# Four graph layers on one core: second-layer logits kept in two PSUM banks, and every engine's round reordered

## What was changed

The logits of the second layer get two PSUM banks, two graphs in each. VectorE adds in place in PSUM, ScalarE writes 0.2 times the sum to `pT` (`leaky_part`, a new call), and VectorE takes the maximum of the bank and `pT`. The buffer `q` goes. Every engine's list for the round is put in another order and the PSUM banks are shared out anew; with that many waits for banks move too. TensorE's last two attention products (`front_att` 2 and 3) stand in the next round, behind the first W1 product and `late_ak`. In the first rounds W1 is loaded ahead of W2, its high and low part are both made by VectorE, and several preparations of weights move later or earlier.

```diff
+        BANK = {"u": (1, 4, 3, 0), "y": (1, 7), "s": (0, 1), "d": (1,), "c2": (4, 2), "h1": (6, 7),
+                "wh": (3, 4, 5, 6), "b1": (2, 7), "att": (5, 6), "h2": (7, 2), "p2": (4, 5, 6, 7),
...
+        def logits(b):
+            return bank("b1", b)[:, 0:2 * C].rearrange("p (g c) -> p g c", g=2)
...
             def front_logits(r, b):
                 for g in (2 * b, 2 * b + 1):
-                    dve.scalar_tensor_tensor(q[:, g, :], bank("b1")[:, g * C:(g + 1) * C], wh12[:, g, 1:2], pen[:, g, :],
-                                             ALU.add, ALU.add).then_inc(S["q_ready"], 1)
+                    row = logits(b)[:, g % 2, :]
+                    dve.scalar_tensor_tensor(row, row, wh12[:, g, 1:2], pen[:, g, :], ALU.add, ALU.add).then_inc(S["q_ready"], 1)
             def front_leaky(r, b):
-                dve.wait_ge(S["q_ready"], r.front(2 * b + 2))
-                dve.scalar_tensor_tensor(pT[:, s, :], q[:, s, :], SLOPE, q[:, s, :], ALU.mult,
-                                         ALU.max).then_inc(S["lz"], 2)
+                dve.wait_ge(S["qs_ready"], r.front(2 * b + 2))
+                dve.tensor_tensor(pT[:, 2 * b:2 * b + 2, :], logits(b), pT[:, 2 * b:2 * b + 2, :],
+                                  ALU.max).then_inc(S["lz"], 2)
...
+            def leaky_part(r, b):
+                act.wait_ge(S["q_ready"], r.front(2 * b + 2))
+                scaled(pT[:, 2 * b:2 * b + 2, :], logits(b), SLOPE).then_inc(S["qs_ready"], 2)
...
+            def w1_parts():
+                dve.wait_ge(S["w1_loaded"], 16)
+                dve.tensor_copy(w1s[0][:], raw_w1).then_inc(S["w1_hi"], 1)
+                dve.wait_ge(S["w1_hi"], 1)
                 dve.tensor_tensor(w1s[1][:], raw_w1, w1s[0][:], ALU.subtract).then_inc(S["w1_ready"], 1)
```

More of the change, by code:

```diff
@@ L74, in gnn_stack @@
     PAIRS = G // 2
-    FIRST_STEADY = 5
-    LAST_SHIFT = 3
+    FIRST_STEADY = 6
+    LAST_SHIFT = 4
     ATT = wqkT.shape[1] // 2
@@ L223, in gnn_stack @@
         S = {n: sem(n) for n in names}
[L225 to L228, removed]
+        BANK = {"u": (1, 4, 3, 0), "y": (1, 7), "s": (0, 1), "d": (1,), "c2": (4, 2), "h1": (6, 7),
+                "wh": (3, 4, 5, 6), "b1": (2, 7), "att": (5, 6), "h2": (7, 2), "p2": (4, 5, 6, 7),
+                "p10": (7, 6, 7, 0), "b2": (4,), "z": (0, 1, 2, 3), "ap": (2, 3, 4, 5), "az": (2, 0),
+                "h3": (5, 6), "vqk": (1, 3, 4, 2), "ak": (7,), "row": (6,), "turn": (1,)}
         def bank(name, k=0):
@@ L292, in load_x @@
             def load_x(r):
-                wait(sp, S["h0_ready"], r.front(G))
-                if not r.steady and r.i in (0, 1, 2, 3,):
-                    wait(sp, S["xb_ready"], r.front(G))
+                wait(sp, S["xb_ready"], r.front(G))
+                if not r.steady and r.i == 0:
+                    wait(sp, S["h0_ready"], r.front(G))
                 sp.dma_start(x_in[:], group(x, r.i + 1)).then_inc(S["x_loaded"], 16)
@@ L302, in hand_adj @@
             def hand_adj(r):
-                wait(sp, S["ak_ready"], r.late(G))
+                if not r.steady and r.i in (GROUPS - 2, GROUPS - 1, GROUPS,):
+                    wait(sp, S["ak_ready"], r.late(G))
                 sp.dma_start(adj_l[:], adj_m[:]).then_inc(S["adj_l_loaded"], 16)
@@ L313, in body @@
                 if r.has_next:
-                    load_x(r)
+                    load_adj(r)
+                if past.has_tail:
+                    store(past)
                 if past.has_mid:
                     hand_adj(past)
+                if r.has_next:
+                    load_x(r)
                 if past.has_front:
                     load_mask(past)
[L319 to L322, removed]
             def opening(r):
@@ L385, in second_rows, with bias_rows @@
             def second_rows(r):
[L386 to L390, removed]
+                pe.wait_ge(S["x1_ready"], r.front(G))
+                spread_rows(ps[:, 2, :], raw_rows[:, 2 * D:4 * D]).then_inc(S["aw_spread"], 1)
+            def bias_rows(r):
+                pe.wait_ge(S["hT_hi"], r.front(2))
+                spread_rows(ps[:, 7, 0:D], raw_bk).then_inc(S["aw_spread"], 1)
+                spread_rows(ps[:, 7, D:2 * D], raw_bv).then_inc(S["aw_spread"], 1)
             def next_s(r, b):
@@ L395, in next_s @@
                 elif b == 1:
-                    if not r.steady and r.i == 0:
-                        wait(pe, S["x1_ready"], r.front(2))
+                    wait(pe, S["vqk_copied"], r.late(1))
                 for g in (2 * b, 2 * b + 1):
@@ L413, in next_y @@
             def next_y(r, c):
[L414 to L417, removed]
+                if c == 1:
+                    wait(pe, S["lz"], r.front(G))
                 pe.wait_ge(S["gt_ready"], r.next(G))
@@ L427, in front_w1 @@
                     pe.wait_ge(S["w1_ready"], 1)
[L428 to L434, removed]
+                if hc == 0:
+                    if not r.steady and r.i in (0, 1,):
+                        wait(pe, S["yT_lo"], r.front(2))
                 pe.wait_ge(S["yT_copied"], r.front(G))
@@ L441, in late_h3 @@
                 if b == 0:
-                    wait(pe, S["p2_copied"], r.mid(3))
+                    wait(pe, S["p2_copied"], r.mid(2))
+                elif b == 1:
+                    wait(pe, S["p10_copied"], r.mid(2))
                 transposes(S["h3_ready"], r.late, "h3", S["h3T_ready"], b)
             def mid_h2(r, b):
+                if b == 0:
+                    wait(pe, S["qak_ready"], r.tail(G))
                 transposes(S["h2_ready"], r.mid, "h2", S["h2T_ready"], b)
@@ L449, in front_h1 @@
                 if b == 0:
-                    wait(pe, S["z1_ready"], r.mid(1))
-                elif b == 1:
-                    wait(pe, S["z1_ready"], r.mid(3))
+                    wait(pe, S["h3T_lo"], r.late(G))
                 transposes(S["h1_ready"], r.front, "h1", S["h1T_ready"], b)
@@ L465, in mid_p2 @@
                     pe.wait_ge(S["weights_lo"], 4)
[L466 to L470, removed]
+                    pe.wait_ge(S["cols_ready"], 4)
+                if g == 2:
+                    wait(pe, S["wex_ready"], r.tail(G))
+                elif g == 3:
+                    wait(pe, S["p10_copied"], r.mid(1))
                 pe.wait_ge(S["h2T_copied"], r.mid(2 * (g // 2) + 2))
@@ L478, in mid_p10 @@
                     pe.wait_ge(S["weights_lo"], 4)
-                    pe.wait_ge(S["cols_ready"], 5)
-                if g == 1:
-                    wait(pe, S["p2_copied"], r.mid(2))
+                    pe.wait_ge(S["cols_ready"], 4)
+                if g == 0:
+                    wait(pe, S["h2T_lo"], r.mid(2))
+                elif g == 1:
+                    wait(pe, S["p2_copied"], r.mid(3))
                 elif g == 2:
-                    wait(pe, S["zb_ready"], r.mid(G))
-                elif g == 3:
-                    wait(pe, S["p10_copied"], r.mid(3))
+                    wait(pe, S["p2_copied"], r.mid(G))
                 pe.wait_ge(S["h2T_copied"], r.mid(2 * (g // 2) + 2))
@@ L491, in mid_b2 @@
             def mid_b2(r):
-                if not r.steady and (r.i in (1, 2,) or r.i == GROUPS):
-                    wait(pe, S["p10_copied"], r.mid(1))
+                wait(pe, S["p2_copied"], r.mid(1))
                 pe.wait_ge(S["sij_ready"], r.mid(G))
@@ L505, in front_w2 @@
                     pe.wait_ge(S["w2_ready"], 3)
[L506 to L511, removed]
+                if g == 0:
+                    wait(pe, S["hT_ready"], r.front(G))
                 pe.wait_ge(S["hT_hi"], r.front(G))
@@ L527, in mid_ap @@
                 if g == 0:
[L528 to L532, removed]
+                    wait(pe, S["x1_ready"], r.front(G))
                 elif g == 3:
-                    wait(pe, S["h3T_lo"], r.late(2))
+                    if not r.steady and r.i == GROUPS:
+                        wait(pe, S["h3T_lo"], r.late(2))
                 pe.wait_ge(S["al_ready"], r.mid(G))
@@ L546, in late_vqk @@
                 elif g == 1:
-                    wait(pe, S["z1_ready"], r.mid(G))
+                    wait(pe, S["wh_kept"], r.front(1))
                 elif g == 2:
-                    wait(pe, S["q_ready"], r.front(G))
-                    if not r.steady and r.i in (GROUPS, GROUPS + 1,):
-                        wait(pe, S["h3T_lo"], r.late(G))
+                    wait(pe, S["wh_kept"], r.front(2))
+                elif g == 3:
+                    if not r.steady and r.i == GROUPS - 1:
+                        wait(pe, S["lz"], r.front(2))
+                    if not r.steady and r.i == GROUPS:
+                        wait(pe, S["vb_ready"], r.mid(2))
                 pe.wait_ge(S["h3T_copied"], r.late(2 * (g // 2) + 2))
@@ L564, in mid_az @@
             def mid_az(r, g):
-                if g == 0:
-                    wait(pe, S["z1_ready"], r.mid(2))
+                if g == 2:
+                    if not r.steady and r.i == GROUPS:
```

(162 more changed lines are left out.)

228 lines of the change are left out of this document (77 added, 151 removed).

## The program it belongs to

```python
# x: [128, 128, 256], adj: [128, 128, 128]
# layer 0: hypergraph convolution twice (W1: 256->512, ReLU, layer norm, W2: 512->256)
H = (adj != 0); w = adj[:, 0, :]
m = Be[:, :, None] * einsum('nce,nch->neh', H, x @ W.T)      # Be = 1 / column count of H
out = Dn[:, :, None] * einsum('nce,neh->nch', H, m) + b       # Dn = 1 / (H w)
# layer 1: graph attention
Wh = h @ W; e = leaky_relu(Wh @ a[:256] + (Wh @ a[256:]).T, 0.2)
att = softmax(where(adj > 0.5, e, -9e15), axis=1); y = elu(att @ Wh)
# layer 2: T = rows of adj * exp(leaky_relu(sj + si + ab, 0.2)) divided by their sums
y = relu(X @ Wk0 + (T X) @ Wk1 + (T T X) @ Wk2 + biases)
# layer 3
q, k = split(x @ Wqk.T); v = x @ Wv.T
y = softmax(sum((q @ k.T / 8) * adj, axis=-1), axis=1) * v
```

## Baseline

| | before |
|---|---|
| time, median of 3 | 1477.46 us |
| time of the profiled execution | 1478.2 us |
| its span in the trace | 1476.2 us |
| PE (TensorE matmul) busy | 1409.3 us, 95% |
| PEld (weight load) busy | 1268.5 us, 86% |
| DVE (VectorE) busy | 1155.9 us, 78% |
| ACT (ScalarE) busy | 1125.7 us, 76% |
| POOL (GpSimd) busy | 963.6 us, 65% |
| mean granted TensorE clock | 0.986 |
| share of PE in the chain that ended last | 82% |

### Its profile

One profiled execution on the slowest core, in us unless ns is written; L12 is line 12 of the kernel. 1 busy time (PEld: TensorE's weight loads), 2 busy tenths in 40 slices (PEclk: granted clock), 3 DMA queues, 4 the chain that ended last, 5 costly groups with the idle time before them and its releaser, 6 DMA issues.

```text
span 1476.2 us, 32698 instructions
## 1 busy us (share of the span) xinstructions
PE 1409.3 (95%) x8920; PEld 1268.5 (86%) x8920; DVE 1155.9 (78%) x4237; ACT 1125.7 (76%) x2538; POOL 963.6 (65%) x974
## 2 busy tenths in 40 slices
PE   7799999999999999999999999999999999999985
PEld 5688989888988888988988988988898988898875
DVE  5777787888787888787888787888788788878663
ACT  4467877877877887778887788887787787787765
POOL 4556666766766766766766766676766676766634
PEclk9799999999999999999999999999999999999998
DMA  3010011111011111111111101111101111101001
GB/s 122 22 37 22 23 51 51 49 36 45 27 44 50 50 36 43 37 34 50 50 43 36 50 21 50 50 43 36 50 21 50 50 44 34 50 23 48 29 29 50
DMA packets 75374, 62.06 MB, mean 42 GB/s; under 512 B 3013, under 2 KB 70985, under 8 KB 75338
## 3 DMA queue, kind: packets, MB, share of 16 engines
q1 hardware_dynamic: 75338, 61.63, 13.3%
HBM read 36.45 MB, written 16.78 MB: 36 GB/s over the span
## 4 chain that ended last, share of the span: by engine, by line
PE 82%; DVE 8%; issue 7%; ACT 1%; DMA 0%; DVEq 0%; POOL 0%; POOLq 0%; ACTq 0%; SPq 0%
PE ps L352 36%; PE ps L337 20%; PE ps L356 18%; PE ps L459 6%; DVE q L1503 2%; PE ps L405 2%; DVE p L1495 1%; DVE qmax L1515 1%; DVE pT L1531 1%; DVE yT_lo L1248 1%; DVE pT L1509 1%; DVE stats L1339 0%; DVE rz L1526 0%; PE ps L619 0%; DMA x_in<-in_x 0%
## 5 line engine op out<-in xcount | busy, mean ns | idle before, releaser
L782 ACT ACTIVATE p<-ps,rs 128x512 f32<-128x512 f32 (+1 forms) x256 | 148.1, 592 | 122.4 <-PE ps L356 93.9
L1126 POOL TENSOR_TENSOR x3n<-p,x 128x512 f32<-128x512 f32 x64 | 82.1, 1282 | 195.3 <-ACT p L859 144.3
L1066 POOL TENSOR_TENSOR rs<-var_e,neg_half 128x4 f32<-128x4 f32 x160 | 165.2, 1032 | 25.6 <-POOL var_e L1064 5.8
L1086 POOL TENSOR_TENSOR hT_lo<-hT,hT_hi 128x512 fp32r<-128x512 f32 x126 | 161.8, 1303 | 22.1 <-ACT hT_hi L801 22.1
L352 PE MATMUL ps<-wl_hi,h2T_hi 128*128 128x258 f32 (+1 forms) x512 | 149.0, 372 | 1.2 <-DVE h2T_lo L1252 0.8
L891 ACT ACTIVATE h<-x,nmean 128x256 f32<-128x256 f32 x256 | 116.4, 504 | 23.5 <-DVE nmean L1358 23.4
L352 PE MATMUL ps<-wl_lo,h2T_hi 128*128 128x258 f32 (+1 forms) x512 | 132.4, 340 | 0.0
L337 PE MATMUL ps<-p,alT 128*128 128x256 f32 (+1 forms) x512 | 131.8, 380 | 0.0
L356 PE MATMUL ps<-wl_hi,h2T_lo 128*128 128x258 f32 (+1 forms) x512 | 131.7, 339 | 0.0
L459 PE MATMUL ps<-ident,h 128*128 128x128 f32 x768 | 112.3, 275 | 6.1 <-ACT h L891 5.1
L1339 DVE BATCH_NORM_STATS2 stats<-x 128x6 f32<-128x256 f32 x256 | 109.1, 426 | 6.7
(11 more groups left out here) (178 smaller groups left out, 4522.7 us busy)
## 6 DMA issues: line engine op xcount, KB each, us to landing
x_in<-in_x SPq DMA_DIRECT2D x32, 512.0 KB, 4.1
out_x<-x SPq DMA_DIRECT2D x32, 512.0 KB, 3.1
adj_f<-in_adjT SPq DMA_DIRECT2D x32, 256.0 KB, 2.8
adj_m<-in_adjT SPq DMA_DIRECT2D x32, 256.0 KB, 2.8
adj_l<-adj_m SPq DMA_DIRECT2D x32, 256.0 KB, 2.3
vqk<-in_l_wk SPq DMA_DIRECT2D x3, 256.0 KB, 5.2
x<-in_w2T SPq DMA_DIRECT2D x1, 512.0 KB, 6.0
x<-in_w1T SPq DMA_DIRECT2D x1, 512.0 KB, 6.8
```

Of the source, the lines that this page charges most:

```text
L782: return act.activation(dst, src, ACT.Copy, scale=scale)
L1066: pool.tensor_tensor(rs[:, layer, :], var_e[:, layer, :], neg_half[:], ALU.pow).then_inc(done, G)
L1086: pool.tensor_tensor(hTs[1][:, hc, :], hT[:, hc, :], hTs[0][:, hc, :], ALU.subtract).then_inc(S["hT_lo"], 1)
```

## Timing with the edit

The edit hardly moved the run time (-0.2%).

The kernel after takes 1473.59 us (median of 13 runs, 1472.96 to 1474.93), the kernel before 1476.6 us (13 runs). The ratio is 0.998, 95% interval 0.9972 to 0.9989. The change wins 3 us, a sixth of the 18 forecast.

What follows compares the result with a forecast made beforehand. The prediction took TensorE to bound the kernel, with only its idle time to win. Its sum was 1477.5 - 18 (the attention-weights wait) - 0.5 (the opening) = 1459 us, range 1447 to 1477 us.

Steps and rivals of the forecast that it cites:

- TensorE bounds the kernel, and only its idle time can be won: Steady stretch: TensorE is busy 295.28 of 300 us and no product is removed, so only its idle time can be won.
- The wait for the attention weights, 0.78 us a round, shrinks to 0 to 0.3 us: TensorE's steady wait for scaled attention weights, 0.78 us a round, shrinks to 0 to 0.3, saving 15 to 23 us.
- Splitting the step brings the first maximum forward by about half a microsecond: VectorE's two 0.2-fold-and-maximum operations, 2.07 us, each become ScalarE pass and PSUM maximum; first pair's maximum about half a microsecond earlier.
- The rest is a new short wait of the W1 product for yT, 0 to 0.3 us: TensorE's W1 product waits for yT, which ScalarE copies behind both softmaxes; this is the remaining 0 to 0.3 us a round.
- The opening wins 0 to 1 us: Idle time between 20 and 60 us, at lowered clock: the new order can win or lose 2 or 3 us; 0 to 1 won.
- The strongest other side, a new wait of over 1 us at the third layer's transposes, about 1486 us: Later attention pair delays next normalisation and transposes `h2`; over 1 us a round replaces 0.78; about 1486 us; slower: 0.16.

## Afterwards

### Why the prediction missed by most of the gain

The forecast was 1459 us, a gain of 18; measured were 1473.59 us, a gain of 3. The main cause is that the new order puts a tiny VectorE operation, the negated mean of 128x2 elements that the second layer's normalisation needs, beside a running GpSimd addition of 1.29 us. There it is held until the addition ends: it takes 0.82 to 0.84 us instead of 0.17, in every round from 300 to 1300 us, and the transposes of the second layer's activations wait for it. With that one operation in a form that also sums into a column that nobody reads, it took 0.155 us beside the same addition, and the kernel 1457.32 us. With the operation unchanged and GpSimd's addition later in its list, it took 0.17 us, and the kernel 1453.93 us.

- *TensorE bounds the kernel, and only its idle time can be won.* Right: the products are the same 8920, and the steady round got shorter only where the gaps between their starts did.
- *The wait for the attention weights, 0.78 us a round, shrinks to 0 to 0.3 us.* Right in kind, short in size. The wait left the steady stretch. The kernel before with the logits split over two PSUM banks, the 0.2-fold on ScalarE and the first row maximum ahead of the second leaky operation, but all else in the old order, took the round from 43.92 to 42.94 us, 0.98 rather than 0.78 at most, and the kernel to 1449.27 us. The term was read from the idle column, which probably leaves out what is booked to the modelled end of the product before. From start to start the gap ahead of the attention product was 1.30 us, against 0.35 without a wait.
- *Splitting the step brings the first maximum forward by about half a microsecond.* It was 1.3 us: with that split the first row maximum starts 1.71 us behind the start of the logits, where it was 3.03. The estimate took 2.07 us for two operations as the work of them, and it left out that the first maximum no longer stands behind the second operation. Two of them need 0.82 us at the least (0.41 each), and over the rest GpSimd was adding; that its additions are the reason is read from the timeline and was not run. With a PSUM operand each takes 0.42 us, always. The Trainium skill, "SBUF — State Buffer", section "SBUF: two separate sides", says that VectorE and GpSimd share a pair of ports as an exclusive lock, taken by a VectorE operation in a two-port mode or with two SBUF inputs against a GpSimd operation that reads SBUF, and that the second to come is blocked until the first is done. The trace agrees for the leaky operation on `q`, which has two SBUF inputs and took up to 1.51 us beside GpSimd's additions. The held mean has one SBUF tensor input and ended within 0.02 us of GpSimd's addition; that fits the lock if it ran in a two-port mode, which no run here shows.
- *The rest is a new short wait of the W1 product for yT, 0 to 0.3 us.* This is the step that failed. That wait shows nowhere in the steady stretch; the new one is at the transposes `h1` of the second pair, about 0.64 us a round by the starts, and 0.58 us a round by the run that removed it. The holds on the third layer's means, the longest of 0.64 us, add to it: with all means in the form that isn't held the round is 42.97 us, 0.22 less again, and the kernel takes 1449.14 us. So the term of 0 to 0.3 us a round measured 0.8. The sum treated an operation's duration as fixed when its neighbours change.
- *The opening wins 0 to 1 us.* It won more, and the end lost it. In the trace the first product starts at 5.36 us instead of 8.11. By the starts of the `vqk,adj_l` products, which stand once in each round, the first steady round begins 2.6 us earlier, the 28 steady rounds are 5.4 us shorter together, and what follows them takes 94.8 us instead of 91.8. That adds up to the 5.0 us between the two spans; the medians lie 3.0 apart. No run took the opening or the end apart.
- *The strongest other side, a new wait of over 1 us at the third layer's transposes, about 1486 us.* The place was near, as one of the long holds is in that layer's mean, but the cause named, the later attention pair, was not it, nor was the size: all holds on the means together cost 24.5 us (1473.59 less 1449.14), and the split had won 27.6.

So the account closes in the total: 27.6 us won by the split, of which 24 were given back. With all means in the other form the new order takes 1449.14 us, and the old order with the split 1449.27. The rounds agree as well (42.97 and 42.94 us). The new order's opening is 3.4 us shorter in the profiled executions and its end 2.5 us longer, so these two nearly cancel. Whether the old order with the split would also gain from the other form was not run.

### What to carry to other kernels

When a list is reordered, look at what each short VectorE operation on SBUF alone will run beside on GpSimd, not only at who waits for whom; a mean duration far above the shortest of the same form can be the sign of a hold. Here the operations came free in three ways: with a PSUM operand, in a form with an accumulator output, and with GpSimd's addition moved. Make the local change and the new order as two kernels, since here the first was worth 27.6 us and both together 3.

### What was not expected of the hardware

- A VectorE operation on only 128x2 elements is held until the GpSimd operation on 128x512 elements that it meets ends: 0.84 us instead of 0.17, and 0.64 in another place. From 300 to 1300 us 92 of the 137 negated means start while GpSimd works on 128x512 elements, and each ends 0.02 to 0.07 us behind the end of that operation. Beside a GpSimd operation on 128x4 elements, 1.03 us long, the mean took 0.17.
- The same operation with an accumulator output took 0.155 us, and 0.082 for reading the column, in all of 140 cases from 300 to 1300 us, with GpSimd's list as in the kernel after. Of these, 93 start while GpSimd works on 128x512 elements, and every one ends before it does. Why this form isn't held no run shows.
- TensorE's idle column understates a wait in a pipelined stretch: 0.79 us were shown where starts give 0.95 (1.30 less 0.35), and 0.24 where they give about 0.64. TensorE's busy time rose by 11.4 us as the kernel became 3 us faster.
